# Routing stage of a fused attention and expert kernel: order of its steps, and 16-bit spreading

**Profile.** One profiled execution on the slowest core, in us unless ns is written; L12 is line 12 of the kernel. 1 busy time (PEld: TensorE's weight loads), 2 busy tenths in 40 slices (PEclk: granted clock), 3 DMA queues, 4 the chain that ended last, 5 costly groups with the idle time before them and its releaser, 6 DMA issues. The chain is left out here.

```text
span 883.0 us, 18112 instructions
## 1 busy us (share of the span) xinstructions
PE 800.7 (91%) x6111; PEld 696.7 (79%) x6112; DVE 620.6 (70%) x1513; ACT 461.4 (52%) x1001; POOL 447.8 (51%) x475
## 2 busy tenths in 40 slices
PE   6899999999999999999999876867889999829996
PEld 5678888888888889888888665767678888728885
DVE  4677777776776776777766735864588899507996
ACT  4465565556556565655655433630355555315663
POOL 0355555555555654645555522522137776534665
PEclk9999999999999999999999976985799999968999
DMA  6401012102101110120110006300424555435652
GB/s 219 131 2 62 20 53 71 49 14 71 59 24 46 59 59 12 59 71 24 36 36 24 16 22 212 111 12 25 148 98 122 135 156 112 49 73 169 187 163 96
DMA packets 51932, 68.57 MB, mean 78 GB/s; under 512 B 8751, under 2 KB 46119, under 8 KB 50727
## 3 DMA queue, kind: packets, MB, share of 16 engines
q1 hardware_dynamic: 45735, 59.51, 21.0%
q0 software_dynamic: 6144, 8.39, 5.4%
HBM read 51.11 MB, written 16.78 MB: 77 GB/s over the span
## 5 line engine op out<-in xcount | busy, mean ns | idle before, releaser
L599 POOL TENSOR_TENSOR a_prob<-a_prob,a_negmax 128x480 f32<-128x480 f32 x128 | 123.6, 986 | 212.0 <-DVE a_negmax L755 212.0
L544 ACT ACTIVATE a_prob<-a_prob,a_rstd_b 128x240 f32<-128x240 f32 x256 | 112.9, 490 | 79.2 <-POOL a_prob L599 77.6
L607 POOL TENSOR_TENSOR a_prob<-a_prob,a_rden 128x480 f32<-128x480 f32 x128 | 126.7, 1011 | 2.2 <-DVE a_rden L765 2.2
L632 DVE TENSOR_TENSOR a_otl<-ap_pv,a_oth 128x512 fp32r<-128x512 f32 x64 | 44.2, 691 | 101.5 <-ACT a_oth L535 101.5
L746 DVE TENSOR_TENSOR a_prob<-ap_sim,a_bias 128x480 f32<-128x480 f32 x128 | 77.6, 648 | 6.6 <-PE ap_sim L415 6.6
L415 PEld LDWEIGHTS ap_sim<-a_kt,a_qt 64*128 64x128 f32 x1024 | 62.1, 187 | 24.2 <-issue 23.1
L330 PE MATMUL ap_job<-a_xth,a_wqhi 128*128 128x256 f32 x256 | 77.8, 304 | 2.6 <-ACT a_v L505 1.8
L428 PE MATMUL ap_t<-ident,a_prob 128*120 128x128 f32 x512 | 71.5, 283 | 7.4 <-POOL a_prob L607 7.4
L755 DVE TENSOR_REDUCE a_negmax<-a_prob 128x4 f32<-128x480 f32 x128 | 76.9, 642 | 0.0
L330 PE MATMUL ap_job<-a_wohi,a_oth 128*128 128x256 f32 x256 | 73.1, 285 | 3.4 <-DVE a_otl L632 3.2
L527 ACT COPY a_pt<-ap_t 120x512 f32<-120x512 f32 x128 | 69.7, 596 | 8.8 <-PE ap_t L428 8.8
(11 more groups left out here) (288 smaller groups left out, 2246.8 us busy)
## 6 DMA issues: line engine op xcount, KB each, us to landing
expert_raw<-in_we SPq DMA_DIRECT2D x8, 1536.0 KB, 7.5
a_xt<-in_xt SPq DMA_DIRECT2D x16, 256.0 KB, 3.3
a_xin<-in_x SPq DMA_DIRECT2D x16, 256.0 KB, 4.1
a_xres<-in_x SPq DMA_DIRECT2D x16, 256.0 KB, 2.8
x<-a_x SPq DMA_DIRECT2D x16, 256.0 KB, 3.9
xn<-a_xn SPq DMA_DIRECT2D x16, 256.0 KB, 2.2
l_x<-x SPq DMA_DIRECT2D x16, 256.0 KB, 3.0
l_xr<-x SPq DMA_DIRECT2D x16, 256.0 KB, 2.7
```

What stands on the lines that cost most here:

```text
L544: last = nc.scalar.activation(ap, ap, ACT.Exp, scale=rstd_x[b.par][:, t:t + 1])
L599: nc.gpsimd.tensor_tensor(ap, ap, negmax[g % 2][:, odd, :].unsqueeze(2).to_broadcast([P, TT * 2, J]), ALU.add).then_inc(shifted, 1)
L607: nc.gpsimd.tensor_tensor(ap, ap, rden[g % 2][:, odd, :].unsqueeze(2).to_broadcast([P, TT * 2, J]), ALU.mult).then_inc(normed, 1)
```

**Starting point.**

| | before |
|---|---|
| median of 3 runs | 886.51 us (884.43 to 887.35) |
| the profiled execution's own time | 884.79 us |
| its span in the trace | 883.0 us |
| granted TensorE clock, mean | 0.945 |
| PE busy / DVE busy / ACT busy / POOL busy | 800.7 / 620.6 / 461.4 / 447.8 us |

**Computes.**

```python
x = x + cross_attention(layernorm(x), ctx_1024)        # 16 heads, softmax
# experts, on layernorm(x) flattened to 4096 x 256
scores = (x_flat @ Wg.T).T                              # 8 x 4096
top_vals, token_idx = jax.lax.top_k(scores, 512)
token_w = jax.nn.softmax(top_vals, axis=-1)
xg = x_flat[token_idx]
h = silu(xg @ W1.T) * (xg @ W3.T)
y = (h @ W2.T) * token_w[..., None]
out = zeros.at[token_idx].add(y);  x = x + out
# second layer, with keys and values from ctx_1024
att = (x_n @ Wq.T + bq) @ (ctx @ Wk.T + bk).T * scale + betas * fside
x = x + softmax(att) @ (ctx @ Wv.T + bv)
x = x + tanh(layernorm(x) @ weight @ aux1 @ aux2 + bias)
```

**Modification.**

- The maximum over the scores, and its all-reduce on GpSimd, are made at the start of routing and not after the search; the subtraction of it stands ahead of the split.
- VectorE makes the one-hots of the second and third group one after the other, ahead of reading the second group's products. TensorE makes the third group's products ahead of the sum of the weights.
- The spreading matmuls take fp16 operands in place of fp32.
- The first fold is split into two halves and the columns into two parts; the fill's order is new, with a part more: (k7, v14, w7, v15) stands between the second group's products and their spread. ScalarE's and GpSimd's order follows, with the first part of the expert weights split ahead of the second fold's centring.
- Two small loads are issued earlier, and the load of the value bias moves to the experts' stage.

```diff
-        quarter = sb("quarter", [P, P + 96])
+        quarter = sb("quarter", [P, P + 96], F16)
...
-        found = [sb(f"found{n}", [32 * (hi - lo), hi - lo, 16]) for n, (lo, hi) in enumerate(OF)]
+        found = [sb(f"found{n}", [32 * (hi - lo), hi - lo, 16], F16) for n, (lo, hi) in enumerate(OF)]
...
-        FILL = ((), ("fold0",), ("fold1",), ("columns", "v0"), ("v1", "v2"),
-                ("fold2", "v3"), ("k0", "w0"), ("k1",), ("w1", "v4"), ("v5", "k2"), ("w2", "v6"), ("v7", "k3"), ("w3", "v8"),
-                ("k4",), ("w4", "v9"), ("v10", "v11"), ("w5",),
-                ("k5",), ("v12", "v13", "k6", "w6", "v14"), ("v15", "k7", "w7"))
+        FILL = ((), ("fold00",), ("fold01",), ("fold1",), ("columns0",),
+                ("columns1", "v0"), ("v1", "v2"), ("fold2",), ("k0", "v3"), ("w0", "v4"), ("k1",), ("w1", "v5"), ("k2",), ("w2", "v6"),
+                ("k3",), ("w3", "v7"), ("v8",),
+                ("k4",), ("w4", "v9", "v10", "k5", "w5", "v11"), ("k6", "v12", "w6", "v13"), ("k7", "v14", "w7", "v15"))
...
             sp.dma_start(wq_n[:, :, :], io["wq1"]).then_inc(fold_in[0], 16)
             sp.dma_start(wk_n[:, :, :], io["wk1"]).then_inc(fold_in[0], 16)
+            sp.dma_start(bq[:, :], io["bq"]).then_inc(small_in, 16)
+            sp.dma_start(bk[:, :], io["bk"]).then_inc(small_in, 16)
...
             sp.dma_start(a1_n[:, :, :], io["ffa1"]).then_inc(fold_in[1], 16)
-            sp.dma_start(bq[:, :], io["bq"]).then_inc(small_in, 16)
-            sp.dma_start(bk[:, :], io["bk"]).then_inc(small_in, 16)
...
                 sp.dma_start(wraw[n][:, :, :], io["we"][n]).then_inc(expert_in, 16)
-            sp.dma_start(value_bias[:, :], io["bv"].rearrange("(a c) -> a c", a=1).to_broadcast([J, D])).then_inc(expert_in, 16)
...
-            beside(1)
-            pool.wait_ge(weight_hi, 1)
-            lower(wvl[:, :, :], wv_t[:, :, :], wvh[:, :, :], wv_lo)
-            beside(2)
-            lower_context(0)
+            pool.wait_ge(max_set, 1)
+            nc.gpsimd.partition_all_reduce(expert_max[:, :], pmax[:, :], P, bass.bass_isa.ReduceOp.max).then_inc(max_all, 1)
...
+            beside(1)
...
+            beside(2)
+            pool.wait_ge(weight_hi, 1)
+            lower(wvl[:, :, :], wv_t[:, :, :], wvh[:, :, :], wv_lo)
+            beside(3)
+            lower_context(0)
+            beside(4)
+            lower_context(1)
...
             pool.affine_select(out=own[:, :, :], in_=own[:, :, :], compare_op=ALU.is_ge, fill=0.0, base=31,
                                pattern=[[32, 4], [0, 16]], channel_multiplier=-1).then_inc(consts, 1)
+            beside(5)
+            pool.wait_ge(weight_hi, 2)
+            lower(gtl[:, :, :], gt[:, :, :], gth[:, :, :], gt_lo)
+            beside(6)
+            lower_expert(0)
+            beside(7)
+            pool.wait_ge(weight_hi, 3)
+            lower(w2l[:, :, :], w2b[:, :, :], w2h[:, :, :], w2_lo)
+            beside(8)
+            lower_context(2)
+            beside(9)
+            lower_expert(1)
...
-            pool.wait_ge(max_set, 1)
-            nc.gpsimd.partition_all_reduce(expert_max[:, :], pmax[:, :], P, bass.bass_isa.ReduceOp.max).then_inc(max_all, 1)
...
-                fold([(square_ps[n][:, m * D:(m + 1) * D], [(lhs[:, k, cols(m)], rhs[:, k, :]) for k in range(KD)]) for m in range(KD)])
...
+                fold([(square_ps[n][:, m * D:(m + 1) * D], [(lhs[:, k, cols(m)], rhs[:, k, :]) for k in range(KD)]) for m in tiles],
+                     KD - 1 in tiles)
...
+                if part == 0:
+                    pe.wait_ge(small_in, 32)
+                    fold([(column_ps[:, m:m + 1], [(wq_n[:, k, cols(m)], bk[:, k:k + 1]) for k in range(KD)]) for m in range(KD)]
+                         + [(column_ps[:, 2 + m:3 + m], [(wk_n[:, k, cols(m)], bq[:, k:k + 1]) for k in range(KD)]) for m in range(KD)], False)
+                    return
...
-                fold([(column_ps[:, m:m + 1], [(wq_n[:, k, cols(m)], bk[:, k:k + 1]) for k in range(KD)]) for m in range(KD)]
-                     + [(column_ps[:, 2 + m:3 + m], [(wk_n[:, k, cols(m)], bq[:, k:k + 1]) for k in range(KD)]) for m in range(KD)]
-                     + [(column_ps[:, 4:5], [(bqb[:, k, :], bk[:, k:k + 1]) for k in range(KD)])]
+                fold([(column_ps[:, 4:5], [(bqb[:, k, :], bk[:, k:k + 1]) for k in range(KD)])]
                      + [(column_ps[:, 5:6], [(onesf[:, :], mean_part[:, k:k + 1]) for k in range(KD)])])
...
             spread_out(0, sum_ps)
             fill(ROUNDS + 2)
             one_hots(1, cnt_ps[0])
+            fill(ROUNDS + 3)
             spread_out(1, cnt_ps[1])
+            one_hots(2, fold_ps)
+            pe.wait_ge(slots_set, 1)
             pe.wait_ge(grown_sum, 1)
-            pe.wait_ge(slots_set, 1)
             nc.tensor.matmul(sum_ps[:, 0:E], onesf[:, :], gsum[:, :], start=True, stop=True).then_inc(grown_sum, 1)
-            one_hots(2, fold_ps)
             pe.wait_ge(slots_set, 2)
             spread_out(2, cnt_ps[1])
 
...
             last.then_inc(summed, 1)
-            act.wait_ge(wv_in, 16)
-            lead(wvh[:, :, :], wv_t[:, :, :])
-            lead_context(0)
             act.wait_ge(small_in, 32)
             act.wait_ge(summed, 1)
             for k in range(KD):
                 nc.scalar.mul(mean_part[:, k:k + 1], row_sum[:, k:k + 1], bk[:, k:k + 1]).then_inc(parts_set, 1)
             nc.scalar.copy(bqb[:, :, :], bq[:, :].unsqueeze(2).to_broadcast([P, KD, P])).then_inc(bc_set, 1)
+            act.wait_ge(wv_in, 16)
+            lead(wvh[:, :, :], wv_t[:, :, :])
+            lead_context(0)
+            lead_context(1)
             centre(0)
             act.wait_ge(fold_read, 1)
             lead(gth[:, :, :], gt[:, :, :])
-            lead_context(1)
+            lead_expert(0)
             centre(1)
             act.wait_ge(folded, 3)
             nc.scalar.copy(w2b[:, :, :], column_ps[:, 2:4].unsqueeze(2).to_broadcast([P, KD, P])).then_inc(bc_set, 1)
@@ -1274,39 +1280,37 @@
             nc.scalar.mul(s0[:, :], column_ps[:, 4:5], D ** -0.5).then_inc(bc_set, 1)
             act.wait_ge(bc_set, 4)
             lead(w2h[:, :, :], w2b[:, :, :])
-            read(3)
-            read(4)
+            lead_context(2)
             read(5)
-            lead_context(2)
             read(6)
-            lead_expert(0)
...
@@ -1319,6 +1323,7 @@
                 ins.then_inc(step_done, 1)
                 dve.wait_ge(step_done, done[0])
 
+            V.tensor_reduce(pmax[:, :], scores[:, :, :], AX.X, ALU.max).then_inc(max_set, 1)
             V.memset(count3[:, :], 0.0)
             V.memset(cand[:, :], 0).then_inc(cand_set, 1)
...
             dve.wait_ge(cand_set, ROUNDS + 1)
             V.tensor_copy(limits[:, :], cand[:, 0:1].to_broadcast([P, P])).then_inc(limits_set, 1)
-            V.tensor_reduce(pmax[:, :], scores[:, :, :], AX.X, ALU.max).then_inc(max_set, 1)
+            dve.wait_ge(max_all, 1)
+            V.tensor_tensor(grown[:, :, :], scores[:, :, :], expert_max[:, :].unsqueeze(2).to_broadcast(wide),
+                            ALU.subtract).then_inc(grown_set, 1)
             dve.wait_ge(limits_turned, 1)
             least = fold_ps[:, 0:P].rearrange("p (e t) -> p e t", e=E)[:, :, 0:1].to_broadcast(wide)
             V.tensor_tensor(split[:, :, 0, :], scores[:, :, :], least, ALU.is_gt).then_inc(split_set, 1)
             V.tensor_tensor(split[:, :, 1, :], scores[:, :, :], least, ALU.is_equal).then_inc(split_set, 1)
-            dve.wait_ge(max_all, 1)
-            V.tensor_tensor(grown[:, :, :], scores[:, :, :], expert_max[:, :].unsqueeze(2).to_broadcast(wide),
-                            ALU.subtract).then_inc(grown_set, 1)
-
             flat = "p e s t -> p (e s t)"
             dve.wait_ge(consts, VALUES)
             dve.wait_ge(counted, ROUNDS + 1)
...
             one_hots(0)
             dve.wait_ge(consts, OWN)
+            own_blocks(0, fold_ps)
+            read_slots(0, sum_ps)
+            one_hots(1)
+            one_hots(2)
             dve.wait_ge(grown_set, 2)
             then(V.scalar_tensor_tensor(out=grown[:, :, :], in0=high[:, :, :], scalar=-0.5, in1=grown[:, :, :], op0=ALU.is_ge, op1=ALU.mult))
-            own_blocks(0, fold_ps)
+            own_blocks(1, cnt_ps[0])
             then(V.scalar_tensor_tensor(out=grown[:, :, :], in0=high[:, :, :], scalar=31.5, in1=grown[:, :, :], op0=ALU.is_le, op1=ALU.mult))
-            read_slots(0, sum_ps)
+            read_slots(1, cnt_ps[1])
             V.tensor_reduce(gsum[:, :], grown[:, :, :], AX.X, ALU.add).then_inc(grown_sum, 1)
-            one_hots(1)
-            own_blocks(1, cnt_ps[0])
-            read_slots(1, cnt_ps[1])
-            one_hots(2)
+            own_blocks(2, fold_ps)
             dve.wait_ge(grown_sum, 2)
             then(V.tensor_copy(count[:, :], sum_ps[:, 0:E]))
             V.reciprocal(expert_inv[:, :], count[:, :])
-            own_blocks(2, fold_ps)
             read_slots(2, cnt_ps[1])
 
...
```

(67 more changed lines are left out.)

**Estimate beforehand.** The prediction took routing, one serial chain from 539 to 622 us alternating between VectorE and TensorE, as the stage acted on. Tail -7.3 us and search +1 us summed to -6.3 us: 880 us, range 874 to 885.

**Outcome.** The kernel needs nearly the same time, 0.29% less.

| | before | after |
|---|---|---|
| median | 886.25 us (884.01 to 887.35, 12 runs) | 883.71 us (879.52 to 885.05, 12 runs) |
| ratio of the times, 95% interval | | 0.9971 [0.9958, 0.9983] |
| span of the profiled execution | 883.0 us | 881.8 us |
| granted TensorE clock, mean | 0.945 | 0.945 |

The change made the kernel 2.5 us faster, where 6.3 us were forecast. The two parts of routing moved in opposite directions. Here "search" runs from VectorE's first write of the candidates to its copy of the limits, and "tail" from that copy to the last write of slots. Each kernel was traced twice.

What follows compares the result with a forecast made beforehand.

Steps and rivals of the forecast that it cites:

- search: Routing's search rounds: about 3 us of early excess removed, later a wait on expert weights; net +1 us.
- tail: Routing after the search: shorter waits and spreads against longer fills, summed to -7.3 us.
- the wait for the maximum: After the search, VectorE's 4.07 us wait goes; the scan starts near 583.9 us, not 587.3: about -3.4 us.
- three spreads: In the tail, each spread falls from about 1.85 us to an estimated 0.5 us with 16-bit matmuls: -4 us.
- VectorE's last one-hots off the path: In the tail, TensorE's idle time before the last group's products, waiting for its one-hots, goes: -4.9 us.
- the new fill ahead of the second spread: TensorE products now between the second one-hot products and their spread, put at +4.5 us.
- the other fill: TensorE's other fill in the tail, expected to grow by about 0.5 us.
- the fill that the forecast started from: The nearest fill before the change (v15, k7, w7), 4.9 us from 597.08 to 602.01 us, used to size the new one.
- a partly higher clock in the new one: The new fill, a third larger, was likely to run at a partly higher clock; put at +4.5 us.
- ScalarE's wait for the expert weights: In the search, weights land at 555.3 us, delaying the second fold's centring; round 7 held to about 561.4 us, not 559.8.
- a loss of clock after a pause: In the later search rounds, the pause may cost clock against about 1.5 us won back; search net +1 us.
- the forecast's way to a slower kernel: Expert-weights stall leaves TensorE slow; several later rounds and both last fills at half clock: 10 us more, about 890; slower 0.06.

**Why the forecast had the direction right and the size wrong.**

**Main cause.** The forecast was 880 us and 6.3 us gained; measured were 883.71 us and 2.5 us. What was missed is a switch of GpSimd's code, seen in the trace as two MODIFY_POOL_CONFIG instructions with idle time behind them. With the all-reduce of the maximum at the start of routing, GpSimd stood 10.64 us before the iota that follows it (the writing of index numbers), behind such a pair; in the kernel before, the iota ran ahead of the all-reduce and had no such wait. The low parts of the context and of the value weights, which GpSimd makes behind the iota, came late by that. TensorE stood 8.18 us before its first value product, and the next count of the search for the limits stands behind that product, so VectorE waited 8.84 us. With the maximum alone put back to its old place, the iota had no wait, the search took 44.3 us, where the changed kernel has 50.6 and 49.5, and the kernel took 881.62 us: 2.1 us less, although the tail behind the search then has the wait for the maximum again.

The Trainium skill bears on this: "GPSIMD Engine Reference", section "Instruction dispatch", says that the first call to freshly loaded code on GpSimd pays a load of about 6 us, with no instruction visible for it. The trace agrees for the way to the all-reduce: 5.62 us in the kernel before, at a DMA share of 0.00. For the way back the measurement decides: 10.64 us while 3 MB of expert weights were being loaded, and 6.8 us when these loads were held back. That about 4 us of it come with these loads rests on one execution, and why is open. The share of time in which the DMA engines were busy doesn't tell it: at 0.63 the way back took 10.64 us, and at 0.64, in the experts' stage of the kernel before, with one load of 1.5 MB in that time, 7.48 us; in front of the early all-reduce the share was about 0.9 and the wait 5.63 to 6.53 us.

**The tail: right in its sum, in part by luck.** The tail runs from VectorE's copy of the limits to the last write of slots. Forecast was -7.3 us. Two traces of each kernel gave 39.8 and 38.7 us before, 32.5 and 31.5 after: -7.25 us. Its terms: the wait for the maximum -3.5 us (forecast -3.4); three spreads from 5.57 to 0.74 us, -4.8 (forecast -4); VectorE's last one-hots off the path, -4.9 (as forecast); the new fill ahead of the second spread +5.7 (forecast +4.5); the other fill +1.2 (forecast +0.5). These add up to -6.3 us; the last 1.0 us is not split up. So the fills were put too low by 1.9 us, and what was put too low on the other side made up for it. Each of the two fills has 30 products where the fill that the forecast started from has 24, a quarter more, where the forecast took the new one for a third larger and the other for nearly the same. The forecast hoped for a partly higher clock in the new one; the granted clock was 0.59 there, and 0.54 in that fill of the kernel before.

**The search: the failed step.** The search runs from VectorE's first write of the candidates to its copy of the limits. Forecast was +1 us; measured +7.2 us (means of 42.3 and 43.4 before, 50.6 and 49.5 after). The forecast said of the maximum made at the start only that its later wait goes. It took the all-reduce for free there and followed the splitting of operands on ScalarE alone. What it did follow comes near: with the maximum put back, the search is 1.4 us longer than before (44.3 in one trace against the mean of 42.85 us), so the early all-reduce is worth 5.8 us of the 7.2. The trace of the kernel before had the price in view: 5.62 us in front of the all-reduce and 7.48 us in front of the first add behind it, in the experts' stage, both without a releaser. What had to be asked is what GpSimd runs behind the all-reduce, and who waits for that.

**ScalarE's wait for the expert weights: a real limit, but hidden.** The forecast let it hold the third value product to about 560.5 us. ScalarE waited 4.85 us, as foreseen, but GpSimd was later still. With the split of the weights alone moved back, the kernel took 884.09 us, no better than the changed one. With the maximum late as well it took 880.63 us, and the search fell to 40.7 us. The two waits run side by side, and only the longer one shows.

**The clock.** The forecast allowed for a loss of clock after a pause. After the 8 us pause TensorE worked at 1.2 GHz from 560 to 569 us (granted clock 0.50), and the third fold of the second layer's weights took 3.76 us in place of 1.96. The rest of the search did not stay slow, as the forecast's way to a slower kernel had it: the granted clock was 0.99 from 569 to 587 us.

**Left open.** Search and tail cancel in the traces: routing takes 82.1 and 82.1 us before, 83.1 and 81.0 after. The measured 2.5 us (ratio 0.9971, interval 0.9958 to 0.9983) are thus not placed, and the direction came out as forecast without the traces showing that it did so for the forecast's reason. In eight traced executions, whose first stage is the same code, the search started between 536.8 and 541.5 us, so single traces can't tell whether the rest lies there. What GpSimd does in a switch can't be read either: between 536 and 560 us the trace of the changed kernel has packets of the tensors' loads alone.

**What to carry to other kernels.**

Before an all-reduce on GpSimd is moved, look for MODIFY_POOL_CONFIG on its line and count two switches, one there and one back. In these traces the second was charged to a later operation (an iota in one kernel, an add in the other), not to the all-reduce; so see who waits for the work queued behind. Put the all-reduce where GpSimd has nothing urgent afterwards: in the kernel before, the way back took 7.48 us in the experts' stage, and nothing waited for it. When two engines wait side by side for different things, removing the shorter wait gains nothing, so both must be followed before either is priced.

**What the runs showed of the hardware that was not expected.**

- The switch of GpSimd's code to the all-reduce took 5.62 us with idle DMA queues, and 5.63 to 6.53 us with DMA engines that were busy for about 0.9 of the time.
- The way back took 10.64 us with 3 MB of weights being loaded and 6.8 us with these held back (one execution); in the kernel before, in the experts' stage, 7.48 us with one weight load of 1.5 MB in that time.
- After the all-reduce two memsets and an affine select ran without a second switch; the iota behind them had one.
- A spread as four 16-bit matmuls took 0.24 us, as eight fp32 ones 1.83 us.
